# A decoder layer on one core: self-attention values in quarters behind each score, loops written out, side work moved, spare rows for skipped scatters

### What does this kernel compute?

```python
# self-attention, 16 heads of 16
attn = softmax(einsum('bhqd,bhkd->bhqk', q, k) * e ** -0.5)
bias = rel_table[rel_index].reshape(-1).reshape(h, s, s)
out = layernorm(einsum('bhqk,bhkd->bhqd', attn + bias[None], v)) * gamma + beta
# cross attention on 77 context rows
scores = where(mask == 0, -1e9, einsum('bhsk,bhtk->bhst', q2, k2))
out = einsum('bhst,bhtk->bhsk', softmax(scores), v2) -> (b, s, d) @ Wu + bu
# feed-forward: top 2 of 8 experts, hidden size 1024
for e in range(8):
    out += combine[:, e:e+1] * (gelu(flat @ W1[e] + b1[e]) @ W2[e] + b2[e])
out = layernorm(0.5 * gelu(flat @ shared_W + shared_b) + the above)
```

### What does the change do?

- Values of a stage are computed in four quarters of 256 queries instead of two halves of 512. A quarter goes behind each score: parts 0 to 2 behind the second to fourth head's scores, and part 3 behind the first head's scores of the stage after.
- The first head's exponentials get a third buffer, and ScalarE waits for free buffers separately for head 0 and head 1.
- The loops over rounds on ScalarE (all 8) and over batch 1 on TensorE are written out.
- The side work stands elsewhere: the transposes of the bias go to stage 1 of the round after, the bias starts half a stage later, the context's parts are spread over rounds 0 and 1, the cross queries go in two parts, and VectorE builds the mask rows behind the context's keys.
- For pairs of tiles that may be skipped, scatters go to spare rows of their own (6 more tiles of rows), and they wait only for a semaphore of their own; VectorE writes the row numbers itself.

```diff
+        def probs_of(stage, h):
+            if h > 0:
+                return probs[:, stage % 2, h, :]
+            return (probs[:, 0, 0, :], probs[:, 1, 0, :], spare_probs[stage // (NKT * NG)])[stage % 3]
...
-            with act.Fori(0, B * NG) as g:
-                for st in range(NKT):
-                    for h in range(HG):
...
-                            act.wait_ge(p_free, NKT * g + (st + 1))
...
+            for stage in range(B * NG * NKT):
+                for h in range(HG):
+                    u = HG * stage + h
+                    if h == 0 and stage >= 3:
+                        act.wait_ge(p_free, stage)
+                    if h == 1 and stage >= 2:
+                        act.wait_ge(p_free, stage + 1)
+                    act.wait_ge(s_ready, u + 1)
+                    nc.scalar.activation(probs_of(stage, h), ps[:, 2 * (u % 2):2 * (u % 2) + 2, :]...,
+                                         ACT.Exp, scale=float(D) ** -0.5).then_inc(s_free, 1)
...
                 for h in range(HG):
-                    last = nc.tensor.matmul(ps[32 * h:32 * h + 32, 4 + half, :], v_grp[buf][:, kt, h, :],
-                                            probs[:, kt % 2, h, 512 * half:512 * (half + 1)],
...
+                    last = nc.tensor.matmul(ps[32 * h:32 * h + 32, 4 + half, at:at + 256], v_grp[n % 2][:, kt, h, :],
+                                            probs_of(stage, h)[:, 256 * part:256 * (part + 1)],
...
-                    for h in range(HG):
+                    scores(st, 0)
+                    if stage >= 2:
+                        values(stage - 2, 3)
+                    for h in range(1, HG):
                         scores(st, h)
+                        if stage >= 1:
+                            values(stage - 1, h - 1)
                         if h % 2 == 1:
-                            if not (b == 0 and g == 0 and st == 0):
-                                values(n, buf, st - 1, h // 2)
                             beside(st, h // 2)
...
-                        if g == 0 and 1 <= st <= 5 and half == 1:
-                            context(st - 1)
-                        if 3 <= st <= 6:
-                            bias(2 * (st - 3) + half)
...
+            context_at = ((0, 2, 1), (0, 4, 1), (0, 7, 0), (1, 4, 0), (1, 6, 0))
+                    if (n, st, half) in context_at:
+                        context(context_at.index((n, st, half)))
+                    if b == 0 and 0 <= 2 * st + half - 7 < NKT:
+                        bias(2 * st + half - 7)
...
-            with pe.Fori(0, NG // 2) as i:
-                for o in range(2):
-                    attention(1, 2 * i + o, o)
+            for b in range(B):
+                for g in range(NG):
+                    attention(b, g, g % 2)
...
+            for n in range(2 * SURE + 2, 2 * PAIRS + 2):
+                c = n - 2 * SURE - 2
+                add_result((n - 1) % 2, n, row_if_run[:, c:c + 1], cond_set)
+            pool.wait_ge(cond_set, 16 * 2 * (PAIRS - SURE))
+            for n in range(2):
+                pool.wait_ge(sums_set, 16 * (2 * SURE + 2 + n))
+                add_result(1 - n, SLOT_TILES - 1 + n, row_at[:, 1 - n:2 - n], sums_set)
...
-                    dve.wait_ge(row_at_set, rows_read)
+                    dve.wait_ge(sums_set, 16 * taken + 16)
                     dve.wait_ge(y_ready, rows_read)
```

More of the change, by code:

```diff
@@ L176, in decoder_layer @@
         probs = r.take([P, 2, HG, S])
+        spare_probs = [Region(0).take([P, S]), Region(ACC_AT).take([P, S])]
         xt = probs.rearrange("p a h s -> p (a h s)")
@@ L246, in decoder_layer @@
         expert_rank = r.take([P, SLOT_TILES])
-        row_f, row_weight = (r.take([P, 2]) for _ in range(2))
+        row_weight = r.take([P, 2])
         row_at = r.take([P, 2], U32)
-        spare_f, row_over = (r.take([P, 1]) for _ in range(2))
+        row_if_run = r.take([P, 2 * (PAIRS - SURE)], U32)
         run_f = r.take([P, PAIRS - SURE])
@@ L301, in decoder_layer @@
             "xs_ps", "xs_ready", "h_ps", "h_sum", "h_act", "ht_ps", "ht_ready", "y_ps", "y_ready"))
-        tag_half, tag_ready, row_at_set, y_sum, spare_set = (sem(n) for n in (
-            "tag_half", "tag_ready", "row_at_set", "y_sum", "spare_set"))
+        tag_half, tag_ready, y_sum, spare_set, row_copied, cond_set = (sem(n) for n in (
+            "tag_half", "tag_ready", "y_sum", "spare_set", "row_copied", "cond_set"))
         y_landed = [sem(f"y_landed{i}") for i in range(len(ROUNDS))]
@@ L445, in _ @@
                         sp.dma_start(rows, zeros_tag.unsqueeze(1).to_broadcast([P, n, DX])).then_inc(xs_zero, 16)
-            sp.dma_start(sums_dram[NT * P:, :], zeros).then_inc(sums_zero, 16)
+            n = 1 + 2 * (PAIRS - SURE)
+            sp.dma_start(sums_dram[NT * P:, :].rearrange("(t p) f -> p t f", p=P),
+                         zeros.unsqueeze(1).to_broadcast([P, n, D])).then_inc(sums_zero, 16)
             with sp.Fori(0, NG // 2) as i:
@@ L635, in _ @@
             pool.wait_ge(sums_zero, 16)
[L636 to L647, removed]
@@ L649, in add_result @@
-            def add_result(buf, n):
+            def add_result(buf, n, rows, landed):
                 pool.wait_ge(y_ready, n)
-                pool.wait_ge(row_at_set, n)
+                nc.gpsimd.indirect_dma_start(
+                    out=sums_dram, out_offset=bass.IndirectOffsetOnAxis(ap=rows, axis=0),
+                    in_=y_sb[:, buf, :], in_offset=None, compute_op=ALU.add).then_inc(landed, 16)
+            for n in range(1, 2 * SURE + 2):
                 pool.wait_ge(sums_set, 16 * n)
-                nc.gpsimd.indirect_dma_start(
-                    out=sums_dram, out_offset=bass.IndirectOffsetOnAxis(ap=row_at[:, buf:buf + 1], axis=0),
-                    in_=y_sb[:, buf, :], in_offset=None, compute_op=ALU.add).then_inc(sums_set, 16)
@@ L657, in _ @@
[L657 to L662, removed]
-                for o in range(2):
[L664 to L668, removed]
+                add_result((n - 1) % 2, n, row_at[:, (n - 1) % 2:(n - 1) % 2 + 1], sums_set)
@@ L721, in _ @@
             act.sem_inc(s_free, 2)
-            with act.Fori(0, B * NG) as g:
-                for st in range(NKT):
-                    for h in range(HG):
-                        u = HG * st + h
-                        if h == 0:
-                            act.wait_ge(p_free, NKT * g + (st + 1))
[L729 to L732, removed]
+            for stage in range(B * NG * NKT):
[6 more added lines that the diff above has]
+                    act.wait_ge(s_ready, u + 1)
+                    nc.scalar.activation(probs_of(stage, h), ps[:, 2 * (u % 2):2 * (u % 2) + 2, :].rearrange("p a n -> p (a n)"),
+                                         ACT.Exp, scale=float(D) ** -0.5).then_inc(s_free, 1)
             def turned_outputs(ch):
@@ L973, in group_outputs @@
                 nc.vector.tensor_copy(o_t[:, 512:1024], ps[:, 5, :]).then_inc(o_out, 1)
+            def group_outputs(b, g):
+                n = NG * b + g
                 dve.wait_ge(o_tr, n + 1)
@@ L1001, in _ @@
             last.then_inc(kv2_ready, 1)
+            link(nc.vector.tensor_scalar(hide[:, :, 0:CTX], mask_sb, 0.0, NEG, ALU.is_equal, ALU.mult))
+            link(nc.vector.tensor_reduce(hide_max[:, :], hide[:, :, 0:CTX], AX.X, ALU.max))
+            nc.vector.tensor_scalar(hide[:, :, CTX], hide_max[:, :], -1.0, NEG, ALU.mult, ALU.add).then_inc(hide_ready, 1)
             dve.wait_ge(kv2_ps, 2)
@@ L1004, in _ @@
                 .then_inc(kv2_ready, 1)
-            for i in range(2):
-                dve.wait_ge(hide_ps, i + 1)
-                nc.vector.tensor_copy(hide_t[0:CTX + 1, S * i:S * (i + 1)], ps[0:CTX + 1, 6, :].bitcast(BF16)).then_inc(hide_out, 1)
             for g in range(NG):
                 nv = VARYING[g]
+                if g == 1:
+                    for i in range(2):
+                        dve.wait_ge(hide_ps, i + 1)
+                        nc.vector.tensor_copy(hide_t[0:CTX + 1, S * i:S * (i + 1)], ps[0:CTX + 1, 6, :].bitcast(BF16)).then_inc(hide_out, 1)
                 dve.wait_ge(bias_ps, g + 1)
@@ L1072, in _ @@
                 nc.vector.tensor_copy(q2_t[0][:, :, bass.ds(256 * g, 256)], pair_q).then_inc(q2_ready, 1)
+                outputs_out(1, g)
                 group_outputs(1, g)
@@ L1341, in round_dve @@
                     sum_hidden(o, 2 * i + (o + 3), 16 * i + 32)
-                    tags(o, 2 * i + (o + 3), bass.ds(2 * i + (o + 2), 1), 2 * i + (o + 1))
-                    result(1 - o, 2 * i + (o + 2), 16 * i + 16 * (o + 1), None if first and o == 0 else 32 * i + 16 * (o + 1))
+                    tags(o, 2 * i + (o + 3), bass.ds(2 * i + (o + 2), 1), 2 * i + (o + 1),
+                         min(2 * i + (o + 1), 2 * SURE + 1) if may_be_skipped else 2 * i + (o + 1))
+                    if may_be_skipped:
+                        n = 2 * i + (o + 2)
+                        dve.wait_ge(tag_ready, n)
```

(110 more changed lines are left out.)

19 lines of the change are left out of this document (8 added, 11 removed).

### What did one profiled run look like?

One profiled execution on the slowest core, in us unless ns is written; L12 is line 12 of the kernel. 1 busy time (PEld: TensorE's weight loads), 2 busy tenths in 40 slices (PEclk: granted clock), 3 DMA queues, 4 the chain that ended last, 5 costly groups with the idle time before them and its releaser, 6 DMA issues.

```text
span 916.3 us, 16268 instructions
## 1 busy us (share of the span) xinstructions
PE 772.2 (84%) x5609; PEld 404.7 (44%) x5610; DVE 377.8 (41%) x1040; ACT 409.8 (45%) x517; POOL 176.5 (19%) x170
## 2 busy tenths in 40 slices
PE   2988799999999999769889943599999999999720
PEld 1462332434333333324444532267766666777510
DVE  5761311020424424463445554164444444444227
ACT  2656599887999898233323303111111111111103
POOL 5001041010000001010040432941222222212330
PEclk9997899999999999889989976799999999999965
DMA  9699589960550500510030184454444444444234
GB/s 210 187 234 180 163 142 234 274 96 2 71 62 10 70 0 1 210 77 1 0 140 1 47 289 147 164 163 117 114 105 114 120 120 116 115 118 108 52 89 117
DMA packets 77297, 104.94 MB, mean 115 GB/s; under 512 B 9164, under 2 KB 62374, under 8 KB 77092
## 3 DMA queue, kind: packets, MB, share of 16 engines
q1 hardware_dynamic: 69948, 92.75, 40.1%
q0 software_dynamic: 7296, 11.47, 6.6%
HBM read 66.04 MB, written 38.16 MB: 114 GB/s over the span
## 4 chain that ended last, share of the span: by engine, by line
PE 65%; DVE 11%; DMA 8%; ACT 7%; issue 6%; SPq 2%; POOL 1%; ACTq 0%; POOLq 0%; DVEq 0%
PE ps L1842 13%; PE ps L1859 12%; PE ps L1556 9%; PE ps L1533 7%; PE ps L1651 6%; ACT arena L730 5%; PE ps L1850 3%; DMA sums_by_row<-arena 3%; PE ps L1723 2%; PE ps L1695 2%; PE ps L1663 2%; PE ps L1652 1%; PE ps L1571 1%; DMA k_parts<-arena 1%; DMA head_rows<-const_head_rows 1%
## 5 line engine op out<-in xcount | busy, mean ns | idle before, releaser
L730 ACT ACTIVATE arena<-ps 128x1024 f32<-128x1024 f32 x256 | 243.7, 1024 | 44.2 <-PE ps L1556 44.1
L1556 PE MATMUL ps<-arena 99*32 99x512 bf16 x2048 | 149.9, 388 | 17.4 <-ACT arena L730 12.8
L1859 PE MATMUL ps<-arena,xh_tag 128*128 x560 | 128.3, 383 | 8.6 <-DVE xh_tag L1306 8.0
L1533 PE MATMUL ps<-arena 128*32 128x512 f32 x1024 | 133.7, 595 | 0.0
L1842 PE MATMUL ps<-arena 128*128 x280 | 129.5, 606 | 0.6 <-ACT arena L809 0.6
L1859 PEld LDWEIGHTS ps<-arena,xh_tag 128*128 128x128 f32 x560 | 104.8, 192 | 22.5 <-issue 9.5
L809 ACT COPY arena<-ps 128x256 f32<-128x256 f32 x35 | 13.0, 372 | 201.6 <-PE ps L1832 201.6
L653 POOL DMA_INDIRECT sums_by_row<-arena x39 | 61.3, 1572 | 212.9 <-DVE arena L1328 197.9
L1556 PEld LDWEIGHTS ps<-arena 99*32 99x32 bf16 x2048 | 41.3, 96 | 118.6 <-ACT arena L730 89.8
L1301 DVE TENSOR_TENSOR xh_tag<-ps,xh_tag 128x1024 f32<-128x1024 f32 x35 | 42.9, 1225 | 89.8 <-PE ps L1842 89.8
L1842 PEld LDWEIGHTS ps<-arena 128*128 128x128 f32 x280 | 51.7, 195 | 53.4 <-issue 53.3
(11 more groups left out here) (228 smaller groups left out, 842.2 us busy)
## 6 DMA issues: line engine op xcount, KB each, us to landing
xh_tag<-in_L_ffn_b SPq DMA_DIRECT2D x35, 512.0 KB, 3.7
rows_by_expert<-arena SPq DMA_DIRECT2D x9, 1950.0 KB, 18.8
arena<-in_L_ffn_W SPq DMA_DIRECT2D x16, 1024.0 KB, 11.3
arena<-k_parts SPq DMA_DIRECT2D x48, 128.0 KB
arena<-q_parts SPq DMA_DIRECT2D x48, 128.0 KB
arena<-rows_by_expert SPq DMA_DIRECT2D x35, 130.0 KB, 2.1
arena<-in_L_ffn_b SPq DMA_DIRECT2D x35, 128.0 KB, 3.1
q_parts<-arena SPq DMA_DIRECT2D x8, 384.0 KB, 2.6
```

The costliest lines, as they stand in the source:

```text
L730: nc.scalar.activation(probs[:, st % 2, h, :], ps[:, 2 * (u % 2):2 * (u % 2) + 2, :].rearrange("p a n -> p (a n)"), ACT.Exp, scale=float(D ...
L1533: last = nc.tensor.matmul(ps[32 * h:32 * h + 32, 4 + half, :], v_grp[buf][:, kt, h, :], probs[:, kt % 2, h, 512 * half:512 * (half + 1)], ...
L1556: last = nc.tensor.matmul(ps[c:c + 32, 2 * (u % 2) + half, :], k_stk[buf][:, h, P * st + c:P * st + c + 32], q_stk[buf][:, h, 512 * half:5 ...
L1859: last = nc.tensor.matmul(ps[:, 6, 0:D], hid_t[:, k, :], w2_sb[:, bass.ds(e, 1), k, :].squeeze(1), start=(k == 0), stop=(k == HID // P - 1))
```

### What were the times without the change?

| | |
|---|---|
| median of 3 runs | 920.68 us (920.45 to 922.68) |
| the profiled execution, time / span | 918.16 us / 916.3 us |
| PE busy | 772.2 us (84%) |
| ACT busy | 409.8 us (45%) |
| DVE busy | 377.8 us (41%) |
| POOL busy | 176.5 us (19%) |
| exponentials of self-attention (L730) | x256, 1024 ns each by the record, 243.7 us in all |

### What was expected?

The prediction took ScalarE's 256 exponentials as self-attention's floor, TensorE close behind, and TensorE as full in the expert stage. Savings of 9 + 6 + 4 + 7 = 26 us gave 895 us, between 882 and 909.

### Did it help?

Change in run time: -3.3%.

The changed kernel took 891.1 us (median of 4 runs, 889.76 to 892.9) beside 921.68 us for the kernel before (920.45 to 925.19); the ratio is 0.9669, with a 95% interval from 0.9643 to 0.9695.

What follows compares the result with a forecast made beforehand.

Steps and rivals of the forecast that it cites:

- Finer interleaving: Self-attention's plain stages: score plus quarter of values (0.87 us) fits within one exponential (0.94 us), closing the idle 0.18 us; 9 us.
- Context: Context values in self-attention: their 4.34 us wait for VectorE goes with the mask work behind the keys; 6 us.
- Table loads: ScalarE's self-attention loop: seven of eight table loads (9.0 us) go, some fell while scores were late; 4 us.
- Tail: Expert stage's end: dummy scatters with own spare rows need not wait for one another; 7 us less.
- The way to a slower kernel: Self-attention's value matmuls: quarters double them and the weight loads; 128 extra groups at 0.25 us add 32 us, giving 927 us.

### Why was the prediction right in its total and wrong in one term?

The main cause of the measured outcome is the even spacing of the values, one quarter behind every score. With the values put back into halves and all else left as changed, the kernel took 904.4 us instead of 891.1 us: 13.3 of the 30.6 us gained (7 to 19 us from end to end of the two intervals; 12.9 us in self-attention by the two traces). With the same quarters put in pairs where the halves had stood it took 907.8 us, and with three of four places used 906.9 us. So the gain comes neither from smaller matmuls nor from most of the spacing, but from the full pattern, in which TensorE never has more than one quarter (0.43 to 0.48 us) ahead of a score in a plain stage. Such a stage then takes ScalarE 3.65 us instead of 3.95 us, as long as four exponentials take without a gap. The second part is the tail: with the scatters alone changed, the kernel took 910.2 us against 920.4 us.

Forecast was 895 us (882 to 909); it came to 891.1 us. Point by point:

- **Finer interleaving, 9 us forecast, 13 us measured.** The mechanism was right: score and quarter together fit into one exponential. Two sizes in it were off, and they partly cancelled. The idle 0.18 us of a stage was taken as all there was to gain, with 3.77 us for four exponentials as the floor; that figure includes the last one's own end, and from start to start four take only 3.65 us, since one begins before the record of the last ends. So a plain stage had 0.3 us to gain, and against the written-out kernel with halves, whose plain stage takes 4.01 us, 0.36 us. And the 0.18 us was counted for all 64 stages as the most there was, while only 34 of the kernel before took under 4.1 us (28 of the one with halves): 28 x 0.36 = 10 us, and the rest came in other stages.
- **Context, 6 us forecast, about 4 us measured** with the mask rows built behind the context's keys and nothing else changed (916.6 against 920.4 us, interval 2.6 to 6.1 us). The term was read from one trace in which the context's values waited 4.34 us and then ran at the lower clock level (granted clock 0.50); two other kernels with the old order show waits of 1.01 and 1.87 us there and a granted clock of 1.00, and with the mask moved a wait of 1.07 us is left. What varied is how late GpSimd let VectorE start on the mask rows. With all the side work moved and the loops written out, but halves, the first round took 36.8 us, against 40.7 us with the mask alone moved; spreading the context's parts over two rounds is the likely reason, and no run has that alone. The seven other rounds cost 3.4 us more in that kernel (251.6 against 248.2 us), so beyond the mask these moves are worth about nothing in sum: the gains of the mask order and of the scatters multiply to 0.9953 x 0.988 = 0.983, and all of the change but the quarters measured 0.9812.
- **Table loads, 4 us forecast, none measured.** This is the step that failed: seven loads of 1.283 us went, fewer of them than thought had stood in the way, and the written-out loop had a price that the sum put at nothing. The kernel with only that loop written out took 920.7 us against 920.4 us. In batch 1 the load stood in the shadow of the cross queries: in its place ScalarE waited 1.89 us for the score, where load and wait had been 1.28 and 0.53 us. In batch 0 the loads gave 2.1 us back. Against that a plain stage became 0.06 us longer, as a separate wait instruction now stood ahead of each stage's first exponential, which then started 0.083 us behind its release instead of 0.023 us. In the seven rounds behind the first this took more than the loads gave: 249.9 against 248.2 us. No run loops the changed kernel's ScalarE, so what the loads are worth beside the even spacing, where that wait instruction no longer shows as idle time in a plain stage, is not measured. The Trainium skill, page "ScalarE: Activation LUTs", section "What ACT_TABLE_LOAD costs", puts a load at about 1283 ns plus a drain of about 1380 ns for every switch to a different set. The traces agree on the 1283 ns; for a reload of the same set they show no such drain, since at one border an exponential runs from 117.32 to 118.36, the load from 118.38 to 119.66, and the next exponential starts at 119.67 us.
- **Tail, 7 us forecast, 8.7 us in the traces** and 7 to 15 us by the times of that part alone. The mechanism fits: the scatters for skipped pairs went to the same spare rows and each waited until the one ahead had landed, 4.5 us apart, and VectorE stood behind GpSimd's row numbers for 7.53 us. With rows of their own they start 1.85 us apart. As VectorE also wrote the row numbers itself from then on, and no run parts the two, the share of each is open. By the Trainium skill, page "DMA: Bandwidth & Descriptors", section "Rules for kernel authors", an accumulating DMA reads its destination and writes it later, so one that shares bytes with another has to wait for its semaphore; separate rows are what lets that wait go. No run here left the wait out on shared rows.
- **The way to a slower kernel, 0.25 us more for each extra group of matmuls (32 us), did not come.** The same quarters in the halves' places made self-attention 0.9 us longer by the traces (289.3 against 288.4 us), and the kernel 3.4 us longer by the medians (907.8 against 904.4 us), with intervals that just overlap.

That the total was near owes something to luck: the interleaving gave 4 us more than its term and the table loads 4 us less. The two are not independent. By the plain stages, about 28 x 0.06 = 1.7 us of the 13.3 us is the price of the written-out loop, won back (an estimate from the traces).

### What carries over to other kernels?

Where two engines are nearly balanced and share only two buffers, no piece of other work between two hand-overs may be longer than the slack of one hand-over; here an exponential took 0.92 us from start to start and a score 0.44 us, so a quarter of 0.47 us fits and a half of 0.86 us does not. Even out all of the pieces, across the border of the stage too: one doubled piece per stage gave the whole gain back. An instruction that goes from an engine's stream is worth only what the other engine has ready for it at that moment, so look there first. Read the floor of a chain from start to start, and count the stages that a gain applies to. And read a stall in more than one trace before it becomes a term of a sum.

### What did the runs show of the hardware that was not expected?

- Written out instead of looped, ScalarE's chain of exponentials had an idle 0.24 to 0.25 us per plain stage instead of 0.18 (a stage of 4.01 to 4.02 us instead of 3.95), in all four kernels with the written-out loop that lack the even spacing. The written-out kernels have an EVENT_SEMAPHORE instruction of 17 ns where an exponential has two semaphores to wait for (64 of them with only the loop written out), and the exponential starts 0.083 us behind its release. The looped kernel has none, and the delay is 0.023 us; in the second stage of the written-out kernel with halves, where only one semaphore is waited for, it is 0.023 us as well. Why the looped form gets by without that instruction, no run shows.
- The first round of self-attention varies from trace to trace (45.9, 41.2 and 42.6 us in the three kernels with the old order of the mask rows), in part with where TensorE's clock falls: the same eight context matmuls took 3.70 us at a granted clock of 0.50, and 1.95 us at 1.00.
